# Decoder layer: first weights' low parts on GpSimd, three banks for the first key products, first query product ahead of the second token half

**Trace summary.** The page is one execution under the profiler, slowest core; times in us unless marked ns, Lnnn a source line. Parts: engine busy times, 40 slices in busy tenths (PEclk is TensorE's granted clock), DMA queues, the critical chain, the costliest instruction groups (busy, mean ns, idle before and its releaser), DMA issues.

```text
span 898.6 us, 15351 instructions
## 1 busy us (share of the span) xinstructions
PE 842.1 (94%) x4956; PEld 689.4 (77%) x4956; DVE 670.3 (75%) x1328; ACT 499.6 (56%) x1324; POOL 542.4 (60%) x544
## 2 busy tenths in 40 slices
PE   3699999999999999999999999999999967889986
PEld 3688888888888888888888888888878843555554
DVE  7636878677777777786878687867787779888973
ACT  2545665666655756565656566656665525444431
POOL 0446867767676757675858676676776716443320
PEclk9899999999999999999999999999999999999998
DMA  7501011111100110111010101100100000000000
GB/s 249 145 29 47 13 48 27 38 32 36 36 25 24 36 36 24 31 41 36 13 48 24 36 13 48 44 28 24 25 24 24 1 1 1 1 24 13 13 24 23
DMA packets 26782, 31.67 MB, mean 35 GB/s; under 512 B 2624, under 2 KB 15168, under 8 KB 26704
## 3 DMA queue, kind: packets, MB, share of 16 engines
q1 hardware_dynamic: 26704, 30.70, 11.4%
HBM read 28.59 MB, written 2.10 MB: 34 GB/s over the span
## 4 chain that ended last, share of the span: by engine, by line
PE 80%; DVE 9%; issue 5%; POOL 3%; ACT 2%; DMA 0%; SPq 0%; POOLq 0%; DVEq 0%; ACTq 0%
PE bank L546 6%; PE bank L544 6%; PE bank L545 6%; PE bank L611 6%; PE bank L612 6%; PE bank L601 6%; PE bank L586 6%; PE bank L574 6%; PE bank L505 4%; PE bank L507 3%; PE bank L506 3%; PE bank L555 3%; PE bank L563 3%; PE bank L595 3%; PE bank L533 2%
## 5 line engine op out<-in xcount | busy, mean ns | idle before, releaser
L1602 POOL TENSOR_TENSOR qr<-qs,cst 128x512 f32<-128x512 f32 x64 | 83.1, 1298 | 152.9 <-ACT qs L951 152.9
L544 PE MATMUL bank<-wq_hi,hT_hi 128*128 128x512 f32 x256 | 110.3, 431 | 0.0
L959 ACT ACTIVATE eq<-qs,qmx 128x128 f32<-128x128 f32 x256 | 99.7, 398 | 13.9 <-DVE qmx L1273 13.9
L951 ACT ACTIVATE qs<-bank 128x512 f32<-128x512 f32 x64 | 38.2, 598 | 122.7 <-PE bank L546 122.7
L611 PE MATMUL bank<-wo_hi,oF 128*128 128x512 f32 x256 | 104.1, 407 | 0.7 <-ACT oF L984 0.7
L1273 DVE TENSOR_REDUCE qmx<-qs 128x4 f32<-128x512 f32 x64 | 43.8, 685 | 77.6 <-ACT qs L951 77.6
L546 PE MATMUL bank<-wq_hi,hT_lo 128*128 128x512 f32 x256 | 101.5, 397 | 0.0
L545 PE MATMUL bank<-wq_lo,hT_hi 128*128 128x512 f32 x256 | 100.6, 393 | 0.0
L612 PE MATMUL bank<-wo_lo,oF 128*128 128x512 f32 x256 | 100.5, 393 | 0.0
L505 PE MATMUL bank<-wkv_hi,hT_hi 128*128 128x256 f32 x256 | 87.5, 342 | 8.2 <-ACT v L900 3.5
L1595 POOL TENSOR_TENSOR qswap<-qs,cst 128x256 f32<-128x256 f32 x128 | 91.6, 738 | 0.0
(11 more groups left out here) (187 smaller groups left out, 2360.5 us busy)
## 6 DMA issues: line engine op xcount, KB each, us to landing
raw<-in_Wq SPq DMA_DIRECT2D x32, 256.0 KB, 2.8
raw<-in_Wo SPq DMA_DIRECT2D x32, 256.0 KB, 2.7
xs<-in_x SPq DMA_DIRECT2D x8, 256.0 KB, 4.4
raw<-in_Wk SPq DMA_DIRECT2D x16, 128.0 KB, 2.3
raw<-in_Wv SPq DMA_DIRECT2D x16, 128.0 KB, 2.9
ctx_sb<-in_ctxT SPq DMA_DIRECT2D x4, 512.0 KB, 6.9
out_x<-fin SPq DMA_DIRECT2D x8, 256.0 KB, 2.0
raw<-in_AT SPq DMA_DIRECT2D x4, 256.0 KB, 2.7
```

The lines of the kernel that those rows point to most:

```text
L544: pe.matmul(Qp[:, :], hi[c], wq_hi[k % 2][:, c, :], start=(c == 0), stop=False)
L959: op = act.activation(eq[:, g, :], qs[:, g, :], ACT.Exp, bias=qmx[:, g:g + 1], accum_out=qsm[:, g:g + 1])
```

**Timings so far.**

- time, median of 3 runs: 900.18 us (900.05 to 901.62)
- profiled execution, own time: 900.8 us
- its span in the trace: 898.6 us
- TensorE (PE) busy: 842.1 us, 94%
- VectorE (DVE) busy: 670.3 us, 75%
- GpSimd (POOL) busy: 542.4 us, 60%
- ScalarE (ACT) busy: 499.6 us, 56%
- granted TensorE clock, mean: 0.986

**Task.**

```python
q = hidden_states @ Wq      # 512 -> 32*128
k = hidden_states @ Wk      # 512 -> 8*128
v = hidden_states @ Wv
g = k
qs = softmax(q); ks_ = softmax(k); gs = log_sigmoid(g) / 16
o_lin = gla_scan(qs, ks_, v, gs)
y = sliding_window_attn(rope(q), rope(k), v)     # window 64
o = (0.5*y + 0.5*o_lin).bfloat16().float() @ Wo
x = x + attn(layernorm(x)); x = x + xattn(layernorm(x), ctx); x = x + ffn(layernorm(x))
```

**Change tried.** GpSimd makes the low parts of weight units 0 to 5 (both key and value units and the four query units of the first head), counted by a semaphore of their own, `w_early`; VectorE makes the others as before. ScalarE rounds units 0 and 1 ahead of the first `rsqrt`, units 2 and 3 right behind it, units 4 and 5 behind the first four blocks. The four loads of units 0 to 3 are issued ahead of token blocks 4 to 7. The key products of groups 0 and 1 go to the banks `Kp` and `PO`, and `Wp` and `PO`, and wait for the low part of their own token block only. The query product of step 0 is moved from the pipeline to the place between the key products of group 0 and the turning of token blocks 4 to 7. On VectorE and ScalarE the softmax of the keys of group 0 goes ahead of the splitting of blocks 4 to 7.

```diff
+EARLY = 6
...
+    def split(u):
+        return (w_early, u + 1) if u < EARLY else (w_ok, u + 1 - EARLY)
+
+    def kv_bank(m, pair):
+        return Kp if m >= 2 else ((Kp, PO), (Wp, PO))[m][pair]
...
             if u >= SLOTS:
-                sp.wait_ge(w_ok, u - SLOTS + 1)
+                sp.wait_ge(*split(u - SLOTS))
...
             if b == HALF - 1:
-                load(0)
-                load(1)
-        load(2)
-        load(3)
+                for u in range(SLOTS):
+                    load(u)
         sp.dma_start(cst[:, K_COS:K_AB], consts[:, K_COS:K_AB]).then_inc(consts_in, 16)
-        sp.dma_start(dec[:, B - 1, :], consts[:, K_AB:K_ALL]).then_inc(sums_in, 16)
         load(4)
         load(5)
+        sp.dma_start(dec[:, B - 1, :], consts[:, K_AB:K_ALL]).then_inc(sums_in, 16)
...
         def project_kv(m, pair, y):
             k, b = m // 2, HALF * (m % 2) + 2 * pair + y
+            if m < 2:
+                pe.wait_ge(hT_lo_ok, b + 1)
             if y == 0:
+                if m == 1:
+                    pe.wait_ge(v_ok, 2 * pair)
                 if pair == 0 and m >= 2:
                     pe.wait_ge(dec_ok, HALF * (m - 1))
-                if pair == 1 or m == 1:
+                if pair == 1 and m >= 2:
                     pe.wait_ge(v_ok, 2 * m + pair)
-                pe.wait_ge(w_ok, NUMBER["kv", k, 1] + 1)
+                pe.wait_ge(*split(NUMBER["kv", k, 1]))
...
         def transpose_kr(m):
             pe.wait_ge(krope_ok, m + 1)
-            pe.wait_ge(v_ok, min(2 * (m + 1) + 2, 2 * NQ))
+            pe.wait_ge(v_ok, min(2 * (m + 1) + 2, 2 * NQ) if m else 1)
...
         for b in range(HALF):
             transpose_h(b)
-        pe.wait_ge(hT_lo_ok, HALF)
         for pair in range(2):
             for y in range(2):
                 project_kv(0, pair, y)
+        project_q(0, 0)
+        project_q(0, 1)
         for b in range(HALF, B):
             transpose_h(b)
-        pe.wait_ge(hT_lo_ok, B)
...
-            if steps(n, 0):
+            if n and steps(n, 0):
                 project_q(n, 0)
...
-            if steps(n, 0):
+            if n and steps(n, 0):
                 project_q(n, 1)
...
+        hi(0)
+        hi(1)
         rsqrt(0)
+        hi(2)
+        hi(3)
         for b in range(HALF):
             hi_h(b)
-        hi(0)
-        hi(1)
+        hi(4)
+        hi(5)
+        copy_kv(0, 0)
         rsqrt(1)
-        copy_kv(0, 0)
         copy_kv(0, 1)
+        gate_abs(0)
+        gate_exp(0)
+        exp_k(0)
         for b in range(HALF, B):
             hi_h(b)
-        gate_abs(0)
-        gate_exp(0)
-        hi(2)
-        exp_k(0)
         gate_ln(0)
-        hi(3)
         gate_hi(0)
         copy_kv(1, 0)
-        hi(4)
-        hi(5)
...
         for b in range(HALF):
             lo_h(b)
-        lo(0)
-        lo(1)
         variances(1)
         normalise(1)
+        softmax_k(0)
         for b in range(HALF, B):
             lo_h(b)
         dve.memset(ones[:, :], 1.0).then_inc(ones_ok, 1)
-        softmax_k(0)
-        lo(2)
         sum_k(0)
         gate_k(0)
-        lo(3)
-        lo(4)
-        lo(5)
...
+        lo_early(0)
+        lo_early(1)
+        pool.wait_ge(h_ok, HALF)
+        for u in range(2, EARLY):
+            lo_early(u)
         pool.wait_ge(consts_in, 16)
         rotate_k_cos(0)
```

More of the change, by code:

```diff
@@ L285, in program @@
     hi_ok = sem("hi_ok")
+    w_early = sem("w_early")
     w_ok = sem("w_ok")
@@ L495, in project_kv @@
             k, b = m // 2, HALF * (m % 2) + 2 * pair + y
+            if m < 2:
+                pe.wait_ge(hT_lo_ok, b + 1)
             if y == 0:
+                if m == 1:
+                    pe.wait_ge(v_ok, 2 * pair)
                 if pair == 0 and m >= 2:
                     pe.wait_ge(dec_ok, HALF * (m - 1))
-                if pair == 1 or m == 1:
+                if pair == 1 and m >= 2:
                     pe.wait_ge(v_ok, 2 * m + pair)
-                pe.wait_ge(w_ok, NUMBER["kv", k, 1] + 1)
+                pe.wait_ge(*split(NUMBER["kv", k, 1]))
             hi, lo = of_token(b)
-            to = Kp[:, y * 2 * D:(y + 1) * 2 * D]
+            to = kv_bank(m, pair)[:, y * 2 * D:(y + 1) * 2 * D]
             for c in range(C):
@@ L542, in project_q @@
                 if b == 0:
-                    pe.wait_ge(w_ok, NUMBER["q", k, c] + 1)
+                    pe.wait_ge(*split(NUMBER["q", k, c]))
                 pe.matmul(Qp[:, :], hi[c], wq_hi[k % 2][:, c, :], start=(c == 0), stop=False)
@@ L609, in project_o @@
                 if b == 0:
-                    pe.wait_ge(w_ok, NUMBER["o", k, g] + 1)
+                    pe.wait_ge(*split(NUMBER["o", k, g]))
                 pe.matmul(Wp[:, :], oF[:, g, :], wo_hi[k % 2][:, g, :], start=(g == 0), stop=False)
@@ L616, in context @@
             pe.wait_ge(ctx_in, 16 * (NT + 1))
+            pe.wait_ge(v_ok, 4)
             for b in range(B):
@@ L795, in down @@
             else:
-                pe.wait_ge(w_ok, NUMBER["q", KVH, C - 1] + 1)
+                pe.wait_ge(*split(NUMBER["q", KVH, C - 1]))
                 pe.wait_ge(x1_ok, N)
@@ L888, in copy_kv @@
         def copy_kv(m, pair):
-            kv = Kp[:, :].rearrange("p (y a d) -> p y a d", y=2, a=2)
+            kv = kv_bank(m, pair)[:, :].rearrange("p (y a d) -> p y a d", y=2, a=2)
             act.wait_ge(kv_ps, 2 * m + pair + 1)
@@ L1648, in own_keys, with lo_early @@
                                spread(hms[:, :], XK), ALU.mult).then_inc(kbd_ok, 1)
+        def lo_early(u):
+            kind, k, c, _ = UNITS[u]
+            pool.wait_ge(hi_ok, u + 1)
+            source = raw[:, u % SLOTS, :]
+            if kind == "kv":
+                op = pool.tensor_tensor(wkv_lo[:, 2 * c:2 * c + 2, :], source.rearrange("p (c d) -> p c d", c=2),
+                                        wkv_hi[:, 2 * c:2 * c + 2, :].bitcast(F32), ALU.subtract)
+            else:
+                op = pool.tensor_tensor(wq_lo[k % 2][:, c, :], source, wq_hi[k % 2][:, c, :].bitcast(F32), ALU.subtract)
+            op.then_inc(w_early, 1)
+        lo_early(0)
[3 more added lines that the diff above has]
+            lo_early(u)
         pool.wait_ge(consts_in, 16)
```

**Forecast.** TensorE was taken to bound the kernel, busy 757.61 of 780 us from 80 to 860 us. Terms 1.9 + 2.5 + 2.0 - 2.8 + 5.0 - 2.0 + 1.7 + 0.8 = 9.1 us saved gave 891.0 us, range 887.0 to 896.0.

**After the run.** Run time went up by 0.6%.

The changed kernel takes 906.05 us (median of 6 executions, 903.84 to 909.67) against 900.39 us (899.68 to 901.62): a ratio of 1.006, 95% interval 1.0042 to 1.0078. It is slower. Run again later it took 903.98 us against 900.32 us, ratio 1.005 (1.0031 to 1.0069); there, five of eight executions lay between 903.87 and 904.04 us and the others reached up to 908.98 us. The profiled execution took 904.16 us, 3.4 us more than the profiled one of before, and its trace accounts for these 3.4 us (span 902.0 us against 898.6, mean granted clock 0.979 against 0.986). For the executions that took still longer no trace of this kernel stands.

What follows compares the result with a forecast made beforehand.

Steps and rivals of the forecast that it cites:

- The step that failed: Stretch from 41.2 to 50.9 us, clock 0.65: the query product's twelve matmuls leave it, saving an estimated 5.0 us.
- 2.0 us back for the waits between the decay products: Old place of the query product: it hid the wait between the decay products, so 2.0 us is given back.
- The moved product itself: Early place of the first query product, at about 22 us: it should take 2.8 us at full clock.
- The low parts on GpSimd: Start of the kernel: six added GpSimd subtractions of about 1.29 us each, about 7.7 us, ending near 20 us.
- the rival that I named: Second token half behind the query product: last weight piece split past 33 us, about 903 us; slower by over 0.2%: 0.06.
- A second, smaller term: Wait for the second half's low parts: the first query product fills it, saving 2.0 us.
- The bank waits: Three waits for a copied bank, 3.5 us: separate banks remove the two early ones, saving an estimated 2.5 us.
- those products now ran at full clock, as forecast: Stretch from 28.8 to 41.2 us, clock 0.86: without the stalls it stays at full clock, saving 1.7 us.
- The charge for the reordered start: Before the first square root: ScalarE rounds two weight pieces, charged 0.8 us against the 2.7 us wait, leaving 1.9.
- time saved in the prologue carries through to the end: Before 80 us: time saved there should carry through, as TensorE is busy 757.61 of 780 us afterwards.

**Why the prediction was wrong.**

The forecast was 891.0 us (887.0 to 896.0), faster with a chance of 0.88. The measured time is 906.05 us against 900.39 us, slower by 0.6%.

- The main cause: **moving the first query product away leaves TensorE mostly idle ahead of the context product, its clock falls to the lower level, and the context product takes 13.55 us instead of 7.09.** The context product is 64 narrow matmuls that prepare the cross attention. TensorE is busy for 1.56 of the 4 us from 34 to 38 us and for 2.38 of the next 4. The clock is at the lower level from 38 to 62 us, and a lead of 7.1 us at the start of the context product becomes a lag of 1.6 us when the next query product is copied. With 21 extra matmuls, whose result nobody reads, put into those idle places the context product took 7.09 us and the kernel 893.83 us; with the same 21 behind the context product it took 13.55 us and the kernel 910.02 us; with the query product alone put back it took 7.09 us and the kernel 898.98 us.
- The step that failed: the forecast credited 5.0 us for the first query product leaving the stretch from 41.2 to 50.9 us, where the clock was 0.65, gave 2.0 us back for the waits between the decay products that it had covered, and put nothing for the work that stands behind. The stretch itself shortened as these 3.0 us say: from the first decay product to the context product it takes 4.94 us (38.91 to 43.85) instead of 8.04 (42.87 to 50.91). But I read the low clock there as a price of the product. It was a price of the idle time around it, and the product was the work during which the clock came back, ahead of 8 us of work that needs it. The context product, for which I charged nothing, took 6.46 us more, and from its start to that copy the changed kernel lost 8.7 us in all. With the clock held up by extra matmuls in the idle places the kernel took 893.83 us, inside the range, and the context product began 7.9 us earlier than before (43.03 against 50.91 us), of the 9.1 us in the sum.
- The moved product itself was sized rightly: it ran from 22.30 to 25.05 us, in 2.75 us (forecast 2.8). The low parts on GpSimd took 1.27 to 1.30 us each (forecast 1.29) and ended at 19.7 us (forecast near 20), so the rival that I named, a second token half held up because the last weights of the query product come late, didn't occur. The rival that did is one that I hadn't named.
- A second, smaller term failed: the 2.0 us wait of the second key products for the low parts of the second token half, which the moved product was to fill. TensorE still waited 1.69 us there, and the second key products began at 28.65 us, nearly as before (28.80). The low parts had become later by about as much: VectorE began to make them at 27.90 us instead of 26.26. In its new order ScalarE takes the exponential of the first keys ahead of rounding these blocks, and waited 2.40 us for VectorE to prepare it. Timeline of the changed kernel:

```profile
26.75 0.63 ACT L932 ACTIVATE ek<-ek 128x512 f32<-128x512 f32 x1 [2.40 <-DVE ek L1259]
27.29 2.04 ACT L877 ACTIVATE hT_hi<-bank 128x512 fp32r<-128x512 f32 x4
```

  No run put this order back alone.
- The bank waits went as forecast: the two early ones are gone, and the copy of the values behind the last of the second key products starts 3.6 us earlier (34.99 against 38.62 us), for this and because those products now ran at full clock, as forecast.
- The charge for the reordered start was too small. I put 0.8 us for ScalarE rounding weights ahead of the square root; the normalised tokens start 2.1 us later (11.60 against 9.50 us). About half is ScalarE, which rounds two weight pieces first and waits 0.23 us for the second to land. The rest is a VectorE operation of 128x4 elements that took 1.17 us, against 0.16 us before. Timeline of the changed kernel:

```profile
8.65 2.50 POOL L1663 TENSOR_TENSOR wkv_lo<-raw,wkv_hi 128x512 fp32r<-128x512 f32 x2 [8.21 <-ACT wkv_hi L887]
8.80 0.63 ACT L887 ACTIVATE wkv_hi<-raw 128x512 fp32r<-128x512 f32 x1 [0.23 <-DMA raw<-in_Wv]
...
9.79 0.16 DVE L1220 TENSOR_TENSOR newt<-rstd 128x4 f32<-128x4 f32 x1 [1.52 <-ACT rstd L873]
...
9.99 1.17 DVE L1222 TENSOR_TENSOR newt<-newt,veps 128x4 f32<-128x4 f32 x1
```

The slow operation ends at 11.16 us, when GpSimd's two subtractions end (8.65 + 2.50 = 11.15); the second of them had begun at 9.88 us, ahead of it. The Trainium skill ("SBUF — State Buffer", Who interferes with whom) says that a VectorE instruction with two inputs in SBUF contends with a GpSimd instruction that reads SBUF, and that the order of issue decides which one blocks the other. The row of 1.17 us agrees; the one ahead of it, at 9.79 us near the seam between the two subtractions, took its usual 0.16 us. The four normalisations of the second token half, which now run beside GpSimd's key rotation, took 2.89 us against 1.92 us, and 3.70 us with the query product put back, where the rotation starts earlier (22.39 us, not 23.03). That the rotation slows them is what these rows suggest. No run took GpSimd's work away, so its price in the total was not measured alone.
- That time saved in the prologue carries through to the end holds: from 80 to 860 us the busy time is the same, and with the idle places filled ahead of the context product its lead of 7.9 us arrived whole at the last attention step (717.64 against 725.62 us). But the hand-over to the cross attention near 730 us is no fixed cost. In the profiled run it took another 1.5 us, at the lower clock, behind an idle place of 2.49 us that both kernels have; the kernel before kept the full clock there, and why stays open.

**What to carry to other kernels.**

Before work is taken out of a sparsely busy stretch of TensorE, look at which work stands behind it: the moved work may be what brings the clock back, and its price at the lower clock is then paid by something longer. A saving in such a stretch is worked out with both levels of the clock for what follows, not with the level that the profile shows. Where GpSimd takes over elementwise work, look for small VectorE operations on the critical chain that run beside it.

**What the runs showed of the hardware that was not expected.**

- TensorE can be busy without a break and stay at the lower clock. From 43.85 us on it ran the context product and the eight matmuls behind it for 15.3 us without leaving 0.50; the clock rose at 62 us, after the next query product had begun at 59.95 us. In the run with extra matmuls behind the context product it rose at about 63 us, after these had begun at 59.36 us.
- At full clock the same 72 matmuls took 8.0 us and kept the full clock, in three traces. In the four others they began at the lower clock and kept that, so in all seven they held the clock that they found.
- One and the same prologue differs between executions. With nearly the same start (normalisation from 11.60 and 11.89 us), the second key products waited 1.69 us in the changed kernel's trace and 2.90 us in the trace with the hand-over's idle place filled. In the second the lower clock followed at once (0.54 from 29.4 to 33 us) and the context product began 2.7 us later (46.51 against 43.85). The normalisations of the second token half took 3.74 us there against 2.89, with GpSimd's key rotation starting at 22.32 us against 23.03.
